# GRU scan: the candidate product from two fp16 parts, input terms spread over the step

## The edit

The candidate's weights get the update's treatment: a scale from their largest exponent, and two fp16 parts. The product `reset * h * 64` is written twice, as fp16 (`rh_high`) and as fp32 (`rh`), and their difference is `rh_low`; each is now one operation over both blocks. Twelve fp16 products replace the fp32 ones, and tanh takes the scale back. The nine input terms of a step are issued in three places (2, 2, 5). The seeds of the update bank and of one of the reset and candidate banks move to the following step; the expert weights' copies are cut in two and moved. At the start the z and h columns of `u` are loaded first, and the columns of both in `w` are scaled.

```diff
+FILL_FRONT = 2
+FILL_MID = 2
...
-            def update_product(parity, sl, m, k, part, state):
-
-                return pe.matmul(gate_steps(Z_GATE, parity, m)[:, sl], uz[:, part, k, m * P:(m + 1) * P], state[:, k, :],
+            def part_product(gate, parity, sl, m, k, part, state):
+
+                at = (gate - Z_GATE) * D + m * P
+                return pe.matmul(gate_steps(gate, parity, m)[:, sl], u_parts[:, part, k, at:at + P], state[:, k, :],
                                  start=False, stop=False, skip_group_check=True)
...
+                    issue(pieces, FILL_FRONT)
+                    pe.wait_ge(s_rh_high, t + 1)
+                    for part in range(2):
+                        for m in range(KC):
+                            for k in range(KC):
+                                part_product(H_GATE, parity, sl, m, k, part, rh_high)
+                    issue(pieces, FILL_MID)
+                    pe.wait_ge(s_rh_low, t + 1)
                     for m in range(KC):
                         for k in range(KC):
-                            if m == 0:
-                                pe.wait_ge(s_rh, t * KC + (k + 1))
-                            last = gate_product(H_GATE, parity, sl, m, k, rh[:, k, :])
+                            last = part_product(H_GATE, parity, sl, m, k, 0, rh_low)
                         last.then_inc(s_cgate, 1)
-                    issue(pieces, FILL)
+                    issue(pieces, FILL - FILL_FRONT - FILL_MID)
...
-                for k in range(KC):
-                    dve.wait_ge(s_r, t * KC + (k + 1))
-                    dve.tensor_tensor(rh[:, k, :], reset[:, k, :], h_old[:, k, :], ALU.mult).then_inc(s_rh, 1)
+                dve.wait_ge(s_r, t * KC + KC)
+                dve.scalar_tensor_tensor(rh_high[:], reset[:], STATE_SCALE, h_old, ALU.mult, ALU.mult).then_inc(s_rh_high, 1)
+                dve.scalar_tensor_tensor(rh[:], reset[:], STATE_SCALE, h_old, ALU.mult, ALU.mult).then_inc(s_rh, 1)
+                dve.wait_ge(s_rh_high, t + 1)
+                dve.wait_ge(s_rh, t + 1)
+                dve.tensor_tensor(rh_low[:], rh[:], rh_high[:], ALU.subtract).then_inc(s_rh_low, 1)
...
-                    act.activation(cand[:, m, :], gate_steps(H_GATE, parity, m)[:, sl], ACT.Tanh).then_inc(s_cand, 1)
+                    act.activation(cand[:, m, :], gate_steps(H_GATE, parity, m)[:, sl], ACT.Tanh,
+                                   scale=u_scale[:, 1, 1:2]).then_inc(s_cand, 1)
...
+                    if s % GS == 0 and not (first_round and parity == 0) and not (last_round and parity == 1):
+                        seed(1 - parity)
...
-                    if s % GS == GS - 1 and not last_round:
-                        seed(parity)
```

More of the change, by code:

```diff
@@ L84, in adaln_attn_ffn_kernel @@
         sb("early_rows", [P, (TILES - TILES // 4) * D], F32, early)
-        uz = sb("uz", [P, 2, KC, D], F16, early)
+        u_parts = sb("u_parts", [P, 2, KC, 2 * D], F16, early)
         h_high = sb("h_high", [P, KC, B], F16, early)
         h_low = sb("h_low", [P, KC, B], F16, early)
-        z_range = sb("z_range", [P, 4], F32, early)
-        z_scale = sb("z_scale", [P, 3], F32, early)
+        rh_high = sb("rh_high", [P, KC, B], F16, early)
+        rh_low = sb("rh_low", [P, KC, B], F16, early)
+        u_range = sb("u_range", [P, 4, 2], F32, early)
+        u_scale = sb("u_scale", [P, 3, 2], F32, early)
         early.close()
@@ L199, in adaln_attn_ffn_kernel @@
         s_hidden_split = sem("s_hidden_split")
[L201 to L204, removed]
+        s_u_first = sem("s_u_first")
+        s_u_range = sem("s_u_range")
+        s_u_spread = sem("s_u_spread")
+        s_u_scale = sem("s_u_scale")
         s_uz = sem("s_uz")
-        s_wz_hi = sem("s_wz_hi")
-        s_wz_split = sem("s_wz_split")
-        s_z_term = sem("s_z_term")
+        s_wzh_hi = sem("s_wzh_hi")
+        s_wzh_split = sem("s_wzh_split")
+        s_scaled_term = sem("s_scaled_term")
         s_h_high = sem("s_h_high")
+        s_rh_high = sem("s_rh_high")
+        s_rh_low = sem("s_rh_low")
         s_h_low = sem("s_h_low")
@@ L334, in _ @@
             sp.dma_start(gate_bias[:].rearrange("p g m -> p (g m)"), gate_bias_in).then_inc(s_bias, 16)
-            z_cols = slice(Z_GATE * D, (Z_GATE + 1) * D)
-            sp.dma_start(u[:, :, z_cols], u_in.rearrange(kview, p=P)[:, :, z_cols]).then_inc(s_uz_raw, 16)
+            zh_cols = slice(Z_GATE * D, (H_GATE + 1) * D)
+            r_cols = slice(R_GATE * D, (R_GATE + 1) * D)
+            sp.dma_start(u[:, :, zh_cols], u_in.rearrange(kview, p=P)[:, :, zh_cols]).then_inc(s_u_first, 16)
             sp.dma_start(stage[:, 0], xT_v[:, :, 0:GCOLS]).then_inc(s_first, 16)
@@ L342, in _ @@
             sp.dma_start(stage[:, 1], xT_v[:, :, GCOLS:2 * GCOLS]).then_inc(s_stage[1], 16)
-            for gate in (R_GATE, H_GATE):
-                cols = slice(gate * D, (gate + 1) * D)
-                sp.dma_start(u[:, :, cols], u_in.rearrange(kview, p=P)[:, :, cols]).then_inc(s_u, 16)
+            sp.dma_start(u[:, :, r_cols], u_in.rearrange(kview, p=P)[:, :, r_cols]).then_inc(s_u, 16)
             def load_x(g):
@@ L372, in _ @@
             sp.wait_ge(s_wsplit, KC)
-            sp.wait_ge(s_wz_split, KC)
+            sp.wait_ge(s_wzh_split, 2 * KC)
             sp.wait_ge(s_vterm, 1)
@@ L396, in _ @@
                 sp.dma_start(parts[at + E:at + 2 * E, :], be[:]).then_inc(s_be_parts, 16)
-            sp.wait_ge(s_z, T)
+            sp.wait_ge(s_cand, (T + 1) * KC)
             load_rows(3)
@@ L525, in _ @@
             act.copy(seq_hi[:, :, 0:GS * B], stage[:, 0, :, 0:GS * B]).then_inc(s_first_hi, 1)
+            r_cols = slice(R_GATE * D, (R_GATE + 1) * D)
             for k in range(KC):
                 act.wait_ge(s_w[k], 16)
[L528 to L531, removed]
+                act.copy(w_hi[:, k, r_cols], w_raw[:, k, r_cols]).then_inc(s_whi, 1)
+            act.wait_ge(s_u_scale, 1)
+            for k in range(KC):
+                for at, gate in enumerate((Z_GATE, H_GATE)):
+                    cols = slice(gate * D, (gate + 1) * D)
+                    act.activation(w_hi[:, k, cols], w_raw[:, k, cols], ACT.Copy,
+                                   scale=u_scale[:, 0, at:at + 1]).then_inc(s_wzh_hi, 1)
+            act.wait_ge(s_scaled_term, 2)
             act.wait_ge(s_opened, 1)
             seed(0)
-            act.wait_ge(s_z_scale, 1)
-            for k in range(KC):
-                z_cols = slice(Z_GATE * D, (Z_GATE + 1) * D)
-                act.activation(w_hi[:, k, z_cols], w_raw[:, k, z_cols], ACT.Copy,
-                               scale=z_scale[:, 0:1]).then_inc(s_wz_hi, 1)
             def input_high(i, parity):
@@ L543, in input_high, with expert_high @@
                 act.copy(hi, stage[:, parity]).then_inc(s_hi, 1)
-            def expert_high(i):
+            def expert_high(i, k):
                 act.wait_ge(s_we_stage, i * 16 + 16)
                 hi, _ = expert_piece(i)
-                act.copy(hi, we_stage[:]).then_inc(s_we_hi, 1)
+                act.copy(hi[:, k], we_stage[:, k]).then_inc(s_we_hi, 1)
             def hidden_high(g):
@@ L567, in scan_step @@
                 act.wait_ge(s_zgate, t + 1)
-                act.activation(update[:], update_bank(parity)[:, sl], ACT.Sigmoid, scale=z_scale[:, 1:2]).then_inc(s_z, 1)
+                act.activation(update[:], update_bank(parity)[:, sl], ACT.Sigmoid, scale=u_scale[:, 1, 0:1]).then_inc(s_z, 1)
                 for m in range(KC):
                     act.wait_ge(s_cgate, t * KC + (m + 1))
-                    act.activation(cand[:, m, :], gate_steps(H_GATE, parity, m)[:, sl], ACT.Tanh).then_inc(s_cand, 1)
+                    act.activation(cand[:, m, :], gate_steps(H_GATE, parity, m)[:, sl], ACT.Tanh,
+                                   scale=u_scale[:, 1, 1:2]).then_inc(s_cand, 1)
             def scan_eight(i, last_round=False):
@@ L578, in scan_eight @@
                     parity = s // GS
+                    if s % GS == 0 and not (first_round and parity == 0) and not (last_round and parity == 1):
+                        seed(1 - parity, (i * (2 * GS) + s) * KC, (1,))
                     if s % GS == 1 and not last_round:
@@ L582, in scan_eight @@
                         hidden_high(i * 2 + (parity - 1))
[L583 to L586, removed]
+                    if s % GS == GS - 1 and not last_round:
                         seed(parity, (i * (2 * GS) + (s + 1)) * KC, (0,))
@@ L589, in scan_eight @@
                         state_high(i * (2 * GS) + s)
-                    if seeds:
-                        seed(parity, (i * (2 * GS) + (s + 1)) * KC, (1,))
+                    if GS <= s < GS + KC:
+                        expert_high(i, s - GS)
             scan_eight(0)
@@ L745, in seed @@
                                 v_term[:, Z_GATE].unsqueeze(1).to_broadcast([P, GS, KC, B])).then_inc(s_seed_z, 1)
-            dve.wait_ge(s_uz_raw, 16)
```

(100 more changed lines are left out.)

## The computation

```python
def step(h, xs):                       # h: 64 x 256, 64 steps one after the other
    xzt, xrt, xht = xs                 # input terms, seq @ W_z, W_r, W
    z = jax.nn.sigmoid(xzt + h @ U_z + vz)
    r = jax.nn.sigmoid(xrt + h @ U_r + vr)
    hh = jnp.tanh(xht + r * h @ U + vh)
    h_new = (1.0 - z) * h + z * hh
    return (h_new, h_new)
...
x = x + attention(scan(x))             # out_t of all steps
x = x + experts(values_by_weight(x))   # top 2 of 8
```

## Where the time went without the edit

| what | value |
|---|---|
| median of three runs | 526.74 us (524.41 to 528.91) |
| profiled execution, its span | 523.04 us, 521.2 us |
| TensorE matmuls, busy in the span | 497.4 us (95%) |
| VectorE, ScalarE, busy in the span | 344.9 us (66%), 203.6 us (39%) |
| granted TensorE clock, mean | 0.993 |
| first reset product of the scan | 16.49 us |
| an ordinary step, first reset weight load to the next step's | 95.17 to 98.70 us |
| its nine input terms, first weight load to the next reset's | 97.63 to 98.70 us |
| reset to candidate weight load, ordinary step | 95.17 to 96.74 us |
| the same, after a step in which all banks are reseeded | 102.23 to 104.01 us |

### Profiler output for the unedited kernel

The page is one execution under the profiler, slowest core; times in us unless marked ns, Lnnn a source line. Parts: engine busy times, 40 slices in busy tenths (PEclk is TensorE's granted clock), DMA queues, the critical chain, the costliest instruction groups (busy, mean ns, idle before and its releaser), DMA issues.

```text
span 521.2 us, 12046 instructions
## 1 busy us (share of the span) xinstructions
PE 497.4 (95%) x3770; PEld 436.5 (84%) x3770; DVE 344.9 (66%) x1031; ACT 203.6 (39%) x611; POOL 48.2 (9%) x79
## 2 busy tenths in 40 slices
PE   7999999999999999998999999996999999999996
PEld 4999999999999999996689898765888888888885
DVE  4766666666666666665667765598666666667665
ACT  3466656656565656555443442420111111111110
POOL 2200000000000000000010101134111111111110
PEclk9999999999999999999999999997999999999999
DMA  7451010101010010002000000001000000000000
GB/s 247 146 191 42 21 40 20 40 20 40 20 40 16 5 40 8 23 2 82 1 0 0 0 1 0 1 1 51 22 21 21 30 20 20 20 30 20 20 20 31
DMA packets 18500, 17.90 MB, mean 34 GB/s; under 512 B 2344, under 2 KB 17968, under 8 KB 18480
## 3 DMA queue, kind: packets, MB, share of 16 engines
q1 hardware_dynamic: 18480, 17.66, 10.3%
HBM read 13.33 MB, written 4.19 MB: 34 GB/s over the span
## 4 chain that ended last, share of the span: by engine, by line
PE 78%; DVE 8%; ACT 6%; issue 4%; POOL 2%; DVEq 1%; DMA 1%; ACTq 0%; SPq 0%; POOLq 0%
PE bank L1350 32%; PE bank L1148 18%; PE bank L1144 10%; PE bank L1225 5%; PE bank L1298 3%; DVE rh L843 2%; ACT reset L566 2%; PE bank L1153 2%; DVE zc L850 1%; PE bank L1288 1%; PE bank L1268 1%; POOL xl L458 1%; DVE hT L852 1%; PE bank L1244 1%; ACT bank L511 1%
## 5 line engine op out<-in xcount | busy, mean ns | idle before, releaser
L1350 PE MATMUL bank<-we_hi,xh 128*128 128x512 f32 x256 | 103.2, 403 | 4.3 <-POOL xl L458 4.0
L1350 PE MATMUL bank<-we_lo,xh 128*128 128x512 f32 x256 | 102.2, 399 | 0.0
L1350 PE MATMUL bank<-we_hi,xl 128*128 128x512 f32 x256 | 102.0, 398 | 0.0
L1052 DVE SCALAR_TENSOR_TENSOR acc_b<-bank,coef,acc_b 128x256 f32<-128x256 f32 x120 | 56.8, 477 | 35.8 <-ACT acc_b L639 35.7
L1148 PE MATMUL bank<-rh,u 128*128 128x64 f32 x512 | 70.5, 280 | 7.1 <-DVE rh L843 3.8
L1148 PEld LDWEIGHTS bank<-rh,u 128*128 128x128 f32 x512 | 62.0, 190 | 14.2 <-DVE rh L843 7.5
L1148 PE MATMUL bank<-hT,u 128*128 (+1 forms) x512 | 64.6, 269 | 1.4 <-DVE hT L852 1.4
L1148 PEld LDWEIGHTS bank<-hT,u 128*128 128x128 f32 x512 | 62.8, 192 | 2.0 <-DVE hT L852 1.6
L1350 PEld LDWEIGHTS bank<-we_hi,xh 128*128 128x128 f32 x256 | 48.6, 190 | 16.5 <-POOL xl L458 4.4
L1144 PE MATMUL bank<-seq_hi,w_hi 128*128 (+1 forms) x192 | 59.2, 308 | 1.6 <-ACT bank L511 1.6
L639 ACT COPY acc_b<-bank 128x256 f32<-128x256 f32 x32 | 11.7, 373 | 125.2 <-PE bank L1363 125.2
(11 more groups left out here) (164 smaller groups left out, 746.5 us busy)
## 6 DMA issues: line engine op xcount, KB each, us to landing
stage<-in_xT SPq DMA_DIRECT2D x16, 256.0 KB, 2.5
rows<-in_x SPq DMA_DIRECT2D x4, 1024.0 KB, 6.8
out<-acc_a SPq DMA_DIRECT2D x32, 128.0 KB, 1.7
we_stage<-in_weT SPq DMA_DIRECT2D x8, 256.0 KB, 2.9
rows<-in_c SPq DMA_DIRECT2D x1, 768.0 KB, 4.6
u<-in_u SPq DMA_DIRECT2D x3, 256.0 KB, 6.2
rows<-in_w SPq DMA_DIRECT2D x2, 384.0 KB, 5.8
wqvk<-in_wqvk SPq DMA_DIRECT2D x1, 192.0 KB, 4.8
```

The lines of the kernel that those rows point to most:

```text
L1052: dve.scalar_tensor_tensor(odd_sum, pair[:, D:2 * D], coef[:, bass.ds(j * E + 2 * q + 1, 1)], odd_sum, ALU.mult, ALU.add).then_inc(s_pair_ ...
L1350: last = pe.matmul(banks[pair_banks[p][q]][:], x[:, p, k, :], w[:, k, cols], start=(n == 0), stop=(n == KC * SPLITS - 1))
```

## On the chip

New time over old: 1.038, so slower.

The changed kernel takes 545.28 us (544.60 to 545.86) against 525.58 us before, measured beside it; the ratio is 1.038, with a 95% interval of 1.033 to 1.043. It is slower by about 20 us.

The account below looks back on a forecast made before the run. TensorE bounded the 3.53 us step; after the change the state's chain through ScalarE and VectorE would exceed its slack. 60 x 0.25 gives 15 us, plus 2 for four last steps and 2 for the start: 543 us, range 528 to 554.

Parts of the forecast that it names:

- TensorE gets less to do: In each scan step, twelve fp16 candidate products cost about 0.5 us, not 0.97; TensorE's own sum falls near 3.0 us.
- The low part comes at 2.5 us of the step, its products end at 2.74 instead of 2.46, the state is done near 4.2 instead of 3.61: In each step, waiting for both resets and three dependent VectorE operations of about 0.29 us delays the candidate and new state.
- The second half of the state is late: At the step's end, both candidate halves come together, so the second's tanh, zc and hT queue about 0.2 us more.
- About 0.25 us a step: In the scan, the lengthened chain beyond its some 0.3 us of slack adds this; 60 steps give 15 us.
- The four steps without input terms lose about 2: In the scan's four steps that have no input terms, about 2 us in all is lost.
- The start of about 2: Before the loop, more weights to scale and split cost 2 us.
- The end near 543: Whole kernel: the estimated total time after adding 15, 2 and 2 us.
- The way to the other side: In the step, overlap cuts waits by 0.3 us: about 3.5 us, end near 522; faster by over 1% got 0.13.

## Review

### Why the prediction was right, and which of its terms were off

The change made the kernel slower, 545.28 against 525.58 us, because it lengthened the way of the state from one step to the next more than it shortened TensorE's work. That way was not the limit before: TensorE's products filled the step of 3.53 us but for 0.23 us ahead of the candidate product. Now the candidate's last products wait for a low part that VectorE makes in three operations, and the step is 3.86 us. The number that shows it: with those products reading the high part, all work kept and only the wait for the low part gone (and two input terms moved behind them), the step fell to 3.49 us and the kernel to 522.10 us.

- **TensorE gets less to do.** Predicted from the update's twelve fp16 products; it held. The weight loads' share of the span fell from 84% to 77%, and they stand idle for 0.59 us ahead of each reset product. Time taken from an engine that then waits is not time gained.
- **The low part comes at 2.5 us of the step, its products end at 2.74 instead of 2.46, the state is done near 4.2 instead of 3.61.** Measured: rh_low ends 2.46 us after the step's first reset load, its weight loads at 2.69, and the second half of the state is written at 4.24. The sum between these points does not come out: 0.28 for the products and 0.2 for the second half lead from 3.61 to 4.09, not to 4.2. And 2.46 is where the next weight load starts; the candidate's own loads ended at 2.54 before, so they moved by 0.15. What lies behind them grew by 0.48 (1.07 to 1.55), not 0.2.
- **The second half of the state is late.** The prediction read the lost time off the second half. In the trace TensorE starts the reset product 0.14 us behind the first half, and waiting for the second half only stretches that product's weight loads from 0.98 to 1.02 or 1.03 us. The first half sets most of the step: it was written 3.11 us into the step before and is written at 3.72 now. Its tanh starts 0.52 later (2.79 against 2.27), since its products too end only with the low part, and takes 0.09 longer. Before, the first half lay 0.42 us ahead of the next reset load; with the hand-over of 0.14 that left 0.28, and 0.61 less 0.28 is the 0.33 by which the step grew.
- **About 0.25 us a step.** An ordinary step grew by 0.33, a step behind a reseeding mostly by 0.1 to 0.2, and the first steps, whose code for VectorE and ScalarE is written out, by about 0.16 (3.42 to 3.58). Over 59 periods of the scan the mean is 0.25, 14.8 us in all; that this mean meets a figure meant for an ordinary step is partly luck. With the fp32 candidate product put back and the rest of the change kept, steps fell to 3.59 and 3.53 us and the kernel to 527.81 us.
- **A link that the sum left out.** Tanh now takes its scale from a column in SBUF and 0.31 us instead of 0.22. With a constant in its place the step fell to 3.76 us, and the kernel took 539.01 us: over a quarter of the 0.33. The sum had no term for it. The Trainium skill, "ScalarE: Activation LUTs", under "What ACT_TABLE_LOAD costs", states about 93 ns for each such pointer operand; the trace agrees with 0.09.
- **The four last steps were mis-sized.** "The four steps without input terms lose about 2": they lost 4.1 over the last three periods. The longer chain alone would account for 1.6 (three steps of 3.5 us against 2.98). The rest is the clock: without input terms TensorE waits in these steps, the granted clock fell to 0.50, and two of them took 4.42 us. With matmuls of zeros in the gap the clock stayed at 1.0 and the steps at 3.5. The Trainium skill, "TensorE: Matmul & The Clock Gate", under "What's actually happening", says that the throttled clock is the default and activity releases it; the rows agree (0.50 with the gaps, 1.0 with zeros in them).
- **The start of about 2.** The pair of profiles shows 1.9, with the input terms' weight loads at 0.19 us in both. Other kernels with the same start wrote their first state up to 4.6 us later than the changed kernel; in the latest of them those loads took 0.33 us up to 20.5 us of the span, at the lower clock. So the term holds for this pair and is not confirmed beyond it.
- **The end near 543.** The base of the sum is not stated: 15, 2 and 2 us on the profiled execution of 523.04 give 542, on the median of 526.74 they give 546.
- **The way to the other side.** A wait shorter by 0.3 us would have given a step of 3.5 and 522 us. It did not happen in the changed kernel. The kernel whose candidate products wait for the high part alone has just that wait less, and took 522.10 us with steps of 3.49.

What fell as a cause: the input terms' new places (all nine at the end again: 545.82 us and a step of 3.86), and the moved seeds and scaled weights, which stay in the kernel with the fp32 candidate product, whose scan takes 222.8 us against 222.9 before the change. What was not run by itself: how much comes from the two candidate halves arriving together. In the trace the second zc now stands behind the first hT, and the second hT starts 1.0 us after the second tanh, against 0.67 before; part of this is tanh's own 0.09.

### What to carry to other kernels

In a loop whose state goes round several engines there are two lengths: the busiest engine's work, and the way of the state. Before splitting an operand to make one engine's products cheaper, write down both; the split costs dependent operations on the way, and the gain ends where that way becomes the longer one. A wait is tested by giving the waiting instruction other data, with all work left in place.

### What the runs showed of the hardware that was not expected

- The same instructions take different steps inside and outside the loop. VectorE and ScalarE run the first eight steps from code that is written out, the middle ones in a loop whose operands have addresses in registers. At full clock the steps take 3.58 us in the first stretch and 3.86 in the loop. VectorE's lines at the start of the scan, to compare with those of the step shown above:

```profile
20.90 0.23 DVE L864 TENSOR_TENSOR zc<-update,cand 128x64 f32<-128x64 f32 x1 [0.47 <-ACT cand L577]
21.16 0.22 DVE L866 TENSOR_TENSOR hT<-zc,kept 128x64 f32<-128x64 f32 x1
```

  hT starts 0.26 us after zc here and 0.36 in the loop (94.39 to 94.75). rh_low, whose operands are fixed, starts 0.39 after rh in both places. The last eight steps are written out again, and hT starts 0.26 after zc there too. Of the 0.28 us between the steps, that is the first part. Another 0.11 lies ahead of rh_high, which starts 0.03 after the second reset activation in the first stretch and 0.14 in the loop. The last 0.06 lies in the reset product, whose weight loads take 0.97 us there and 1.03 in the loop, where they wait for the second half of the state. That the register address costs the 0.10 is read from this comparison and was not tested by itself.
- TensorE's clock fell by half in steps where its matmuls were busy for 0.79 of 2 us, and stayed down over stretches that then showed 1.29 to 2.00 of 2 us busy at the slower clock; the kernel before, with 1.61 to 1.97 of 2 us in its last steps, kept it.
